# The last stage's weighted sum: odd tiles moved from VectorE to TensorE with diagonal matrices

**Trace summary.** The page is one execution under the profiler, slowest core; times in us unless marked ns, Lnnn a source line. Parts: engine busy times, 40 slices in busy tenths (PEclk is TensorE's granted clock), DMA queues, the critical chain, the costliest instruction groups (busy, mean ns, idle before and its releaser), DMA issues.

```text
span 611.5 us, 14625 instructions
## 1 busy us (share of the span) xinstructions
PE 531.6 (87%) x4151; PEld 464.3 (76%) x4152; DVE 472.2 (77%) x1202; ACT 282.1 (46%) x696; POOL 328.7 (54%) x402
## 2 busy tenths in 40 slices
PE   4879899999988999997799899977999999999800
PEld 1567677888877988896676778866999999999700
DVE  3688989889743699888886887757777777777697
ACT  3455555565455664553325446425444444444300
POOL 2357777777756463725477778601444444444510
PEclk9999999999999999999799999988999999999955
DMA  8521122222500521212339966666644444445954
GB/s 302 188 73 61 49 84 57 74 86 84 179 1 1 147 78 45 78 50 86 119 99 376 346 190 212 190 198 203 188 123 138 121 129 132 125 131 179 376 186 137
DMA packets 68696, 85.93 MB, mean 141 GB/s; under 512 B 10688, under 2 KB 59712, under 8 KB 68640
## 3 DMA queue, kind: packets, MB, share of 16 engines
q1 hardware_dynamic: 58480, 63.34, 33.8%
q0 software_dynamic: 6864, 18.88, 8.5%
q10 hardware_dynamic: 3296, 3.03, 1.5%
HBM read 53.72 MB, written 29.40 MB: 136 GB/s over the span
## 4 chain that ended last, share of the span: by engine, by line
PE 38%; DVE 8%; issue 4%; ACT 1%; DMA 1%; SPq 0%; DVEq 0%; ACTq 0%; POOLq 0%
PE bank L2286 13%; PE bank L1988 7%; PE bank L2304 4%; PE bank L2006 4%; PE bank L2306 3%; PE bank L2270 3%; PE bank L2296 3%; DVE wda_lo L2257 2%; DMA results<-yb,xe 1%; ACT s_a_hi L1710 1%; DVE s_a_lo L1845 1%; DVE hid L1836 1%; DVE sh L1855 0%; DVE wdt L2213 0%; DVE hid L1838 0%
## 5 line engine op out<-in xcount | busy, mean ns | idle before, releaser
L2159 POOL DMA_INDIRECT results<-yb,xe x79 | 76.0, 961 | 111.9 <-DVE yb L2238 107.9
L1649 POOL DMA_INDIRECT dispatched<-rows,slot x64 | 67.6, 1056 | 18.8 <-issue 12.7
L2286 PE MATMUL bank<-wgu_hi,xT_hi 128*128 x158 | 59.3, 375 | 5.9 <-DVE xT_lo L2219 5.9
L2232 DVE TENSOR_TENSOR e_hT_lo<-bank,e_hT_hi 128x256 fp32r<-128x256 f32 x79 | 33.5, 425 | 33.2 <-ACT e_hT_hi L2192 31.5
L2286 PE MATMUL bank<-wgu_hi,xT_lo 128*128 x158 | 51.8, 328 | 0.0
L2286 PE MATMUL bank<-wgu_lo,xT_hi 128*128 x158 | 51.8, 328 | 0.0
L758 DVE TENSOR_TENSOR probs<-bank,causal 128x512 f32<-128x512 f32 x64 | 39.7, 683 | 12.4 <-PE bank L948 12.4
L2192 ACT CAST e_hT_hi<-bank 128x256 fp32r<-128x256 f32 x79 | 29.5, 373 | 41.5 <-PE bank L2296 40.9
L2187 ACT ACTIVATE e_sg<-bank 128x176 f32<-128x176 f32 x79 | 25.1, 318 | 49.8 <-PE bank L2286 49.8
L613 POOL TENSOR_TENSOR orms<-omse,neghalf 128x16 f32<-128x16 f32 x16 | 47.1, 2946 | 0.3
L1988 PE MATMUL bank<-h3T_hi,wsg_hi 128*128 128x512 f32 x88 | 36.9, 419 | 3.9 <-PEq L149 1.7
(11 more groups left out here) (244 smaller groups left out, 1865.2 us busy)
## 6 DMA issues: line engine op xcount, KB each, us to landing
xe<-dispatched SPq DMA_DIRECT2D x79, 128.5 KB, 2.1
trig<-t_trig SPq DMA_DIRECT2D x16, 512.0 KB, 3.7
wgu_raw<-expert_gu SPq DMA_DIRECT2D x16, 352.0 KB, 8.9
xt<-L_attn_x SPq DMA_DIRECT2D x32, 128.0 KB, 3.2
wgu_hi<-results SPq DMA_DIRECT2D x8, 512.0 KB, 8.6
wgu_lo<-results SPq DMA_DIRECT2D x8, 512.0 KB, 7.1
dispatched<-fill SPq DMA_DIRECT2D x4, 520.0 KB
x_rows<-h_all SPq DMA_DIRECT2D x16, 128.0 KB, 2.0
```

What stands on the lines that cost most here:

```text
L1649: pool.indirect_dma_start(out=dram["dispatched"], out_offset=bass.IndirectOffsetOnAxis(ap=slot[:, k, t:t + 1], axis=0), in_=rows[:, t, :], ...
L2159: pool.indirect_dma_start(out=dram["results"], out_offset=bass.IndirectOffsetOnAxis(ap=xe[r][:, E:E + 1].bitcast(INT), axis=0), in_=yb[:, ...
L2232: nc.vector.tensor_tensor(hT[1][:, q, :], hT_bank[p][:, 0:2 * P], hT[0][:, q, :].bitcast(F32), ALU.subtract).then_inc(S["h_lo"], 1)
L2286: mm = nc.tensor.matmul(gu_bank[p][:, 0:GU], xT[xn_][:, p, k, :], wgu[wn][:, k, e, :], start=(k == 0 and i == 0), stop=(k == KB - 1 and i ...
```

**Old kernel.**

- three executions: 612.86, 615.84, 618.54 us (median 615.84)
- the profiled execution: 613.34 us, span 611.5 us
- busy over the span: PE 87%, DVE 77%, POOL 54%, ACT 46%
- mean granted TensorE clock: 0.961

**Reference program.**

```python
topk_w, topk_idx = jax.lax.top_k(routing_probs, K)          # K = 4
topk_w = topk_w / topk_w.sum(axis=-1, keepdims=True)
combine = (jax.nn.one_hot(topk_idx, E, dtype=x.dtype) * topk_w[..., None]).sum(1)
shared = _silu_mul(x @ shared_gate_up.T, SI) @ shared_down.T
shared = shared * jax.nn.sigmoid(x @ shared_gate_vec.T)
def step(acc, ew):
    w_gu, w_d, cw = ew
    h = _silu_mul(x @ w_gu.T, I)
    return (acc + h @ w_d.T * cw[:, None], None)
sparse, _ = jax.lax.scan(step, acc0, (expert_gate_up, expert_down, combine.T))
return (shared + sparse).reshape(orig_shape)
...
x = x + gb * _L0_ffn_ref(h, ...)
```

**Patch.** The odd tiles (`MIXED`, 8 of them) leave VectorE's passes. For each of them and each choice, ScalarE writes a 128 x 128 matrix with the tile's 128 weights on its diagonal (the identity matrix scaled row by row, L2213 of the changed kernel) into one of 8 buffers. TensorE multiplies `ys[k]` of that tile by the matrix in float32 and accumulates the four choices in a PSUM bank of the tile's own, 8 banks for 8 tiles (L2347). VectorE keeps the even tiles (`SUMMED`); in its last pass it adds, behind each even tile, the base row to the next odd tile's bank (L2274). The output DMAs stay on ScalarE, in the order of the tiles, behind its 32 matrices.

```diff
-    SUMMED = range(NT)
+    s_diag, s_used, s_mixed, s_last = sem("c_diag"), sem("c_used"), sem("c_mixed"), sem("c_last")
+    SUMMED, MIXED = range(0, NT, 2), range(1, NT, 2)
+    DIAGS = 8
+    diag = nc.alloc_sbuf_tensor_at("diag", [P, DIAGS, P], F32, offset=home["s_x4"])
...
+    mixed_bank = bank
...
-        for t in SUMMED:
-            act.wait_ge(s_sum[TOPK - 1], t + 1)
+        act.wait_ge(S["x4_in"], 16)
+        for k in range(TOPK):
+            for n, t in enumerate(MIXED):
+                c = k * len(MIXED) + n
+                wait(act, s_used, c - DIAGS + 1)
+                nc.scalar.activation(diag[:, c % DIAGS, :], ident[:, :], ACT.Identity, scale=weights[:, k, t:t + 1]).then_inc(s_diag, 1)
+        for t in range(NT):
+            if t in MIXED:
+                act.wait_ge(s_last, t // 2 + 1)
+            else:
+                act.wait_ge(s_sum[TOPK - 1], t // 2 + 1)
             act.dma_start(out_tiles[t, :, :], acc[:, t, :]).then_inc(s_out, 16)
...
                 nc.vector.scalar_tensor_tensor(acc[:, t, :], ys[k][:, t, :], weights[:, k, t:t + 1],
                                                acc[:, t, :] if k else rows[:, t, 0:E], ALU.mult, ALU.add).then_inc(s_sum[k], 1)
+                if k == TOPK - 1:
+                    dve.wait_ge(s_mixed, n + 1)
+                    nc.vector.tensor_tensor(acc[:, t + 1, :], mixed_bank[n][:, 0:E], rows[:, t + 1, 0:E], ALU.add).then_inc(s_last, 1)
...
+        for k in range(TOPK):
+            for n, t in enumerate(MIXED):
+                c = k * len(MIXED) + n
+                if k == 0 and n == 0:
+                    pe.wait_ge(S["h_lo"], EUSED)
+                if k == 0 and n == 6:
+                    pe.wait_ge(S["y"], EUSED)
+                pe.wait_ge(s_diag, c + 1)
+                pe.wait_ge(s_ys[k][t // QUARTER], 16)
+                mm = nc.tensor.matmul(mixed_bank[n][:, 0:E], diag[:, c % DIAGS, :], ys[k][:, t, :], start=(k == 0), stop=(k == TOPK - 1))
+                if k < TOPK - 1:
+                    mm.then_inc(s_used, 1)
+                else:
+                    mm.then_inc(s_mixed, 1)
```

**Outcome.** The edit saved 1.6% of the run time.

The changed kernel takes 604.45 us, median of four runs (603.10 to 606.84), against 614.35 (612.60 to 618.54) for the kernel before in the same comparison: a ratio of 0.9841, 95% interval 0.9803 to 0.9879. A second comparison, six runs against eleven, gives 604.63 against 614.79, ratio 0.9829 (0.9798 to 0.9861). Predicted were 605.0, with 601.5 to 611.5.

The account below looks back on a forecast made before the run. VectorE's sums, then ScalarE's output issuing, were taken as the bound. 24 fewer sums (-9.5 us) put the span at 602.0; 603.8 from the profile and 606.3 from the median gave the middle, 605.0 us, range 601.5 to 611.5.

Parts of the forecast that it names:

- S + 10.0: First output DMA issued 10.0 us after S, the start of VectorE's first sum.
- The block of outputs: From first output issue to end of span, paced by ScalarE's issuing: 9.7 us, moving as a whole.
- The stage: From VectorE's first sum to the end of the span: 29.2 us before, forecast 9.5 us shorter.
- The middle between profile and median: Total time: 603.8 us from the profiled execution, 606.3 from the runs' median; the middle, 605.0, was predicted.
- 0.44 a matmul: TensorE's new float32 matmuls of 256 columns: 0.44 us each, between 0.43 and 0.56.
- 0.30 a matrix: ScalarE's diagonal matrices of 128 columns: 0.30 us each, between 0.20 and 0.50.
- Pairs on VectorE: VectorE's fourth pass: one sum plus one addition out of PSUM takes at most 0.81 us.
- Their landing doesn't depend on the sums: Choice 3's loads: landing 3.5 (first quarter) to 7.0 us (last) after issue, unaffected by the sums.
- choice 3's loads become the bound: Rival at the last choice's loads: landing 3 us later, 1 to 3 us of the gain lost; chance 0.04.
- VectorE's waits for `mixed_bank`: none: Sign in VectorE's fourth pass: it never waits for TensorE's PSUM banks.
- The rival of a dip at 581: TensorE's clock dips at 581 and recovers: outputs 0.5 to 1.5 us later, span 602.5 to 603.5; chance 0.18.
- The rivals of a low, swinging or stalling TensorE: TensorE: clock stays low, no change, 0.08; alternates, gain 5.3 us, 0.06; weight loads not hidden, 16 us slower, 0.04.

Follow-up runs that it names:

- e5_six: Changed kernel with only six odd tiles on TensorE, two given back to VectorE's sums: 606.04 us.
- e2_hold: Changed kernel with ScalarE waiting for all four loads of choice 3 before issuing the first output: 607.69 us.
- e8_slack: Changed kernel with eight more matmuls of the same size on TensorE before those of choice 3: 604.74 us.
- the first profile: First profiled execution of the changed kernel, unaltered: 603.10 us, span 601.3.
- e1_again: Changed kernel run again unaltered: 606.34 us, beside 615.10 of the kernel before.
- e7_change5: Changed kernel run again unaltered: from first sum to end of span 19.90 us; no total time given.
- e10_again: Changed kernel run once more unaltered: from first sum to end of span 20.08 us; no total time given.
- e9_extra: Changed kernel with GpSimd storing six more 128 KB blocks to output tiles 10 to 15 while choice 3 loads: 605.61 us.
- e3_warm: Changed kernel with seven more matmuls on TensorE between the fourth and fifth of choice 3: 603.75 us.
- e6_two_queues: Changed kernel with SyncE issuing the odd outputs and ScalarE the even ones: 604.08 us, ratio 0.9832 to the kernel before.

**Why the prediction was right.**

*The sums and the first output.* Forecast S + 10.0, measured S + 10.04 in every unaltered profile; 24 sums fewer at 0.397 are the gain, and e5_six shows the price per tile by giving two back.

*The block of outputs.* Forecast 9.7 us "as a whole". It is 9.68 and 9.74 where no load runs beside it (e5_six, e2_hold), 9.9 to 10.0 beside them: a term undersized by up to 0.3 us. The stage is then 20.0 (mean of 20.06, 19.90, 20.08), not 19.7, and the gain 29.2 - 20.0 = 9.2 us. With the mean S of 582.5 and 1.8 us around the span, 582.5 + 20.0 + 1.8 = 604.3; the medians are 604.45 and 604.63. The medians of the two kernels differ by 9.9 and 10.2, with intervals, from the ratios, of 7.4 to 12.1 and 8.5 to 12.4, and 9.2 lies in both. The middle between profile and median, 605.0, was the right place. That it was met to within 0.6 us is partly luck: S alone moves by 5.4 us from one execution to another, and the stage before is known from one profile. What the runs bear out is the stage's gain of 9.2 us where 9.5 was forecast.

*TensorE.* Forecast 0.44 a matmul of 0.43 to 0.56. Sixteen matmuls, 32 records, took 7.07 us in e8_slack, the last record 0.38 of it: (7.07 - 0.38)/31 = 0.216 a record, 0.43 a matmul. Half of the 512-column price was right, and the lower end was the right one to choose. The 0.13 of the 128-column row holds less run-out than the forecast leaned on: with the last record's 0.28 taken off, its records are (1.06 - 0.28)/7 = 0.11 apart. TensorE began 2.8 us ahead of S in the first profile, where the forecast had 2.1.

*ScalarE.* Forecast 0.30 a matrix; eight took 2.45 us, the last 0.40 of it: (2.45 - 0.40)/7 = 0.29. The last matrix ends 1.4 us before the first output (588.49 and 589.91 in the first profile), the forecast had 1.0. VectorE's first read of a bank has 1.15 (e8_slack). The eight matrices on ScalarE's timeline in the first profile:

```profile
574.89 2.45 ACT L2213 ACTIVATE diag<-ident,weights 128x128 f32<-128x128 f32 x8
```

*Pairs on VectorE.* At most 0.81 was the forecast; they are 0.72 to 0.73 apart, since the addition out of PSUM lets the next instruction begin after 0.33.

*The step that failed.* "Their landing doesn't depend on the sums": choice 3's loads were taken over from the earlier trace rows with 7.0 us for the last, a single profile's value, as a fixed cost. The loads of the four unaltered profiles took 6.4, 7.0, 7.4 and 9.2 us, and in the first profile the late third quarter (8.4 us, 6.3 before) held VectorE's fifth pair. There it cost 21.4 - 20.0 = 1.4 us, in the way of the rival "choice 3's loads become the bound", 1 to 3 us, to which 0.04 was given; one in four profiles, few as they are, says that this was too little. The rival asked how late the first quarter would have to be, 3 us; a third quarter 2.1 us late was enough. With it fell "VectorE's waits for `mixed_bank`: none", which holds in e1_again, e7_change5 and e10_again. That the landing can depend on what is stored beside it is shown by e9_extra alone, with 0.79 MB of GpSimd's stores. That the kernel's own outputs make the loads late is not shown: the last load takes 6.4 to 7.4 us with them and 7.4 without (e2_hold), e3_warm had its outputs as early as the first profile and its loads in time, and in the first profile and in e6_two_queues loads were behind before an output's packet moved. Why just those two executions were hit stays open.

*The clock.* The rival of a dip at 581 did not come in the unaltered profiles, but e6_two_queues has it, in a part where it does not differ from the change: TensorE busy for 0.27 of the stretch before 579, waiting for `yb`, then 0.51 and 0.50 in the next two. Its first 16 matmuls took 8.35 us instead of 7.07. VectorE waited 0.59 us once, and the first output came 0.14 us late. The forecast had 0.5 to 1.5: the slack took more of it. The rivals of a low, swinging or stalling TensorE did not occur: the clock stands at 1.00 in the first profile from 576 until TensorE's stop, and in e1_again from 576 to 600.

**What to carry to other kernels.**

A late engine's work may be handed to engines that stand idle beside it as long as the hand-over has slack at its first read; measure that slack by adding work to the helper until someone waits (here 1.15 us). When a stage is shortened so that its loads lose their cover, do not carry one profile's landing over as a fixed cost: here the last load took 6.4 to 9.2 us in four executions of one kernel, and stores added beside it made it 10.7. And once an issuing queue is no longer the pace, look at what stands next before adding a queue: here the transfers took back the 1.5 us that a second queue had won.

**What the runs showed of the hardware.**

- A float32 matmul of 128x256 is two records 0.216 us apart, 0.43 us, at a granted clock of 1.00; at 0.50 the records of the first profile's last four matmuls are 0.43 us apart, 0.85 us a matmul, and the four took 3.75 us instead of 1.89 (e3_warm).
- The granted clock fell while TensorE stood, twice in view: in the first profile after its stop at 591.1 (1.00 in 592 to 593, 0.68 in the next half microsecond, then 0.50 to 598), and in e9_extra after 591.5 (0.57 in 592 to 596). Late data cost TensorE twice, by the wait and by the slower matmuls behind it.
- A load's landing varies by 1 us between equal executions (6.4 to 7.4 for the last quarter), and by more in the first profile (9.2). There the tail was one of the 16 DMA engines: 39 packets in 1.62 us at a share of 6.6%. With 0.79 MB of GpSimd's stores beside it the same quarter took 10.7.
